# Moving the weight pass of a ternary transformer layer: w1 and w3 sums to GpSimd's queue in single pieces, w2 quantization out of the attention loop

**Trace summary.** How to read it: one execution, slowest core, us unless ns; L and a number is a source line. 1 busy time by engine, 2 the same in 40 slices (tenths; PEclk the granted TensorE clock), 3 DMA queues, 4 the chain that set the end, 5 groups by cost and what they waited for, 6 DMA issues and landing times.

```text
span 3090.5 us, 19125 instructions; the slowest of 8 cores (3078.0 to 3090.7 us)
## 1 busy us (share of the span) xinstructions
PE 1651.6 (53%) x6824; PEld 707.7 (23%) x6824; DVE 792.0 (26%) x1147; ACT 1022.3 (33%) x886; POOL 16.4 (1%) x34
## 2 busy tenths in 40 slices
PE   0492544200044445444431587888888766788760
PEld 0140211100011112211110333333333322333330
DVE  0020000000023332333335544444444430000013
ACT  0332323433487778777715100000000000110125
POOL 0000000000000000000000000000000000000000
PEclk9996766555566666666755799999999987888885
DMA  9748655445432212222030533333333332111102
GB/s 220 191 166 221 193 183 191 161 185 204 168 137 110 110 73 92 110 110 106 27 123 0 203 110 119 113 123 120 112 122 110 111 129 91 55 52 40 55 19 109
DMA packets 42928, 376.50 MB, mean 122 GB/s; under 512 B 3926, under 2 KB 4182, under 8 KB 6870
## 3 DMA queue, kind: packets, MB, share of 16 engines
q1 hardware_dynamic: 38134, 350.13, 30.8%
q0 software_dynamic: 4704, 25.17, 4.8%
HBM read 361.13 MB, written 39.32 MB: 130 GB/s over the span
## 4 chain that ended last, share of the span: by engine, by line
DMA 36%; ACT 24%; PE 17%; DVE 13%; issue 8%; SPq 0%; DVEq 0%; ACTq 0%
DMA af<-w_sb 31%; PE pH L901 11%; ACT L475 9%; ACT af L328 7%; DVE ab L750 6%; DVE ab L747 3%; ACT ab L475 3%; DMA ab<-w2qs 3%; ACT L328 2%; PE psR L443 1%; PE psR L460 1%; PE pH L787 1%; PE pH L703 1%; PE psO L450 1%; DVE af L601 1%
## 5 line engine op out<-in xcount | busy, mean ns | idle before, releaser
L787 PE MATMUL pH<-ab 128*128 128x512 bf16 x2752 | 640.5, 395 | 147.3 <-DVE ab L759 108.7
L443 PE MATMUL psR<-ab 128*128 128x512 bf16 (+3 forms) x384 | 129.1, 394 | 635.1 <-DVE ab L498 634.3
L787 PEld LDWEIGHTS pH<-ab 128*128 128x128 bf16 x2752 | 273.6, 101 | 513.9 <-issue 225.7
L901 PE MATMUL pH<-ab 128*128 128x512 bf16 x1376 | 334.8, 410 | 101.2 <-DMA ab<-w2qs 101.2
L475 ACT ACT_TABLE_LOAD x256 | 328.4, 1283 | 138.8 <-PE psA L422 117.8
L801 ACT ACTIVATE af<-pH,af 128x1024 f32<-128x1024 f32 x43 | 47.9, 1115 | 705.5 <-DVE ab L759 698.7
L328 ACT ACT_TABLE_LOAD x46 | 59.0, 1283 | 569.3 <-DMA af<-w_sb 569.3
L498 DVE TENSOR_TENSOR ab<-ab 128x128 bf16<-128x128 bf16 x256 | 55.8, 223 | 720.5 <-ACT ab L475 720.5
L328 ACT ACTIVATE af<-af 128x6144 f32<-128x6144 f32 (+2 forms) x46 | 229.5, 4990 | 0.5
L747 DVE TENSOR_SCALAR ab<-af 128x2048 bf16<-128x2048 f32 x86 | 110.6, 1286 | 401.0 <-DMA af<-w_sb 401.0
L901 PEld LDWEIGHTS pH<-ab 128*128 128x128 bf16 x1376 | 142.0, 104 | 290.3 <-issue 151.7
(11 more groups left out here) (97 smaller groups left out, 1141.6 us busy)
## 6 DMA issues: line engine op xcount, KB each, us to landing
af<-w_sb SPq DMA_DIRECT2D x88, 1024.0 KB, 4.9
af<-w_sb SPq DMA_DIRECT2D x32, 2752.0 KB, 12.0
af<-w_sb SPq DMA_DIRECT2D x28, 3072.0 KB, 10.3
w2qs<-ab SPq DMA_DIRECT2D x16, 1376.0 KB, 5.6
ab<-w2qs SPq DMA_DIRECT2D x16, 1376.0 KB, 5.9
ab<-xkvT POOLq DMA_DIRECT2D x8, 1024.0 KB, 49.3
ab<-wq_sb POOLq DMA_DIRECT2D x16, 512.0 KB, 9.5
af<-xq SPq DMA_DIRECT2D x8, 1024.0 KB, 15.7
```

Source lines behind the costliest of these rows:

```text
L443: tensor.matmul(psR[:, b2 * 512:b2 * 512 + n2], ones128, abf(A_PT + OFF[kc] + b2 * 512, n2), start=(kc == 0), stop=stop)
L787: last = tensor.matmul(ps[:, b2 * 512:(b2 + 1) * 512], lhs, abf(A_XKV + ec * 1024 + b2 * 512, 512), start=(ec == 0), stop=(ec == NEC - 1))
L901: last = tensor.matmul(ps[:, b2 * 512:(b2 + 1) * 512], lhs, abf(A_G + hc * 1024 + b2 * 512, 512), start=(hc == 0), stop=(hc == NHC - 1))
```

**Timings so far.**

| | us |
|---|---|
| Median of 2 runs | 3091.63 (3088.01 to 3095.24) |
| The profiled execution, its time | 3093.21 |
| Its span, slowest core | 3090.7 |
| Spans of the 8 cores | 3078.0 to 3090.7 |
| PE busy | 1651.6 |
| ACT busy | 1022.3 |
| DVE busy | 792.0 |

**Task.**

```python
def _L0_attn_ref(x, Wq, bq, Wk, bk, Wv, bv):
    q = jnp.einsum('bse,hed->bhsd', x, Wq) + bq[None, :, None, :]
    ...
    scores = jnp.where(causal, -jnp.inf, q @ k.T / sqrt(d))
    attn = jax.nn.softmax(scores, axis=-1)
    ...
def ternary_quant(w):
    s = jnp.mean(jnp.abs(w))
    q = jnp.clip(jnp.round(w / s), -1.0, 1.0) * s
    return w + jax.lax.stop_gradient(q - w)
...
h1 = jnp.einsum('bsd,hd->bsh', x, ternary_quant(w1))
h3 = jnp.einsum('bsd,hd->bsh', x, ternary_quant(w3))
g = jax.nn.silu(h1) * h3
return jnp.einsum('bsh,dh->bsd', g, ternary_quant(w2))
```

**Modification.** The sums of w2 stay on SyncE's queue. Those of w1 and w3 become 86 pieces of 1 MB, loaded by GpSimd's queue behind its wq loads, into two buffers with a semaphore each, so that the sum of a piece waits for that piece alone. They stay in ScalarE's program ahead of attention. The quantization of w2 is cut in halves of a piece, with two staging buffers of its own (2752 columns each), and its VectorE instructions now all stand ahead of the attention loop. The small matmuls that make w2's threshold move up before head 7 of the query projection.

```diff
+        ab2_pieces = [("w1", hc) for hc in range(NHC)] + [("w3", hc) for hc in range(NHC)]
+        NAB2 = len(ab2_pieces)
         def p_abs_sync(sync):
             W(sync, "ld", LD_CONSTS)
-            for i, p in enumerate(abs_pieces):
+            for i in range(NEC):
                 if i >= 2:
                     W(sync, "fS", i - 1)
...
+        def p_ab2_gp(gpsimd):
+            W(gpsimd, "fS", FS_PRE)
+            for j in range(NAB2):
+                w, hc = ab2_pieces[j]
+                dsrc = d_w1 if w == "w1" else d_w3
+                if j >= 2:
+                    W(gpsimd, "fS", FS_PRE + j - 1)
+                INC(gpsimd.dma_start(out=aff(F_AB2 + (j % 2) * 2048, 2048),
+                                     in_=dsrc[hc]), "la" if j % 2 == 0 else "lb", 16)
+        on("gpsimd", p_ab2_gp)
+
+        def p_ab2_scalar(scalar):
+            for j in range(NAB2):
+                W(scalar, "la" if j % 2 == 0 else "lb", 16 * (j // 2 + 1))
+                buf = aff(F_AB2 + (j % 2) * 2048, 2048)
+                INC(scalar.activation(buf, buf, AF.Abs,
+                                      accum_out=aff(F_PAR + NEC + j, 1)), "fS", 1)
+        on("scalar", p_ab2_scalar)
...
         def p_w2p_sync(sync):
             for ec in range(NEC):
...
                 if ec >= 1:
-                    W(sync, "fq", FQ_MF + 2 * ec)
+                    W(sync, "fq", FQ_MF + 2 * (2 * ec))
                     w2p_ld[("out", ec - 1)] = INC(
                         sync.dma_start(out=d_w2q[ec - 1], in_=abf(A_W2QS, HIDP)),
                         "ld", 16)
+                for half in range(2):
+                    q = ec * 2 + half
+                    if q < 2:
+                        W(sync, "fS", NEC)
+                    else:
+                        W(sync, "fq", FQ_MF + 2 * (q - 1))
+                    w2p_ld[("in", q)] = INC(
+                        sync.dma_start(out=aff(F_QIN + (q % 2) * HHALF, HHALF),
+                                       in_=d_w2[ec][:, half * HHALF:
+                                                    (half + 1) * HHALF]), "ld", 16)
...
-        def emit_w2p_quant(ec):
...
+        def p_w2p_vec(vector):
+            W(vector, "fq", FQ_MF)
+            W(vector, "pm", 24)
+            for q in range(2 * NEC):
+                ec, half = divmod(q, 2)
+                W(vector, "ld", w2p_ld[("in", 2 * (q // 2) + 1)])
+                st = aff(F_QIN + (q % 2) * HHALF, HHALF)
+                qq = abf(A_W2QS + half * HHALF, HHALF)
...
+        on("vector", p_w2p_vec)
...
         for idx in range(256):
             p_att_vector_idx(idx)
-            h, kc = divmod(idx, 16)
-            if kc == 9:
-                emit_w2p_quant(h)
```

More of the change, by code:

```diff
@@ L65 @@
 F_PAR = 14768
+F_QIN = 4528
+F_AB2 = 432
 F_W1S = 432
@@ L104, in _build_nc @@
         sems = {}
-        for name in ["ld", "lg", "st", "lc", "fT", "fS", "fV",
+        for name in ["ld", "lg", "la", "lb", "st", "lc", "fT", "fS", "fV",
                      "sc", "ex", "mk", "av", "rev", "rc", "oev",
@@ L259, in _build_nc, with emit_mini_finalize, p_mini_v1, p_mini_t1 @@
         on("gpsimd", p_gp2)
+        _mini = {}
+        def emit_mini_finalize():
+            def p_mini_v1(vector):
+                W(vector, "fS", NEC)
+                INC(vector.reduce_sum(aff(F_MF + 3, 1), aff(F_PAR + 0, NEC), AX.X),
+                    "fq", 1)
+            on("vector", p_mini_v1)
+            def p_mini_t1(tensor):
+                W(tensor, "pe", 31)
+                W(tensor, "fq", 1)
+                INC(tensor.matmul(psR[0:1, 0:1], onescol, aff(F_MF + 3, 1),
+                                  start=True, stop=True), "fT", 1)
+            on("tensor", p_mini_t1)
+            FT_MF1 = cnt["fT"]
+            def p_mini_v2(vector):
+                W(vector, "fT", FT_MF1)
+                INC(vector.tensor_scalar(af[0:1, F_MF:F_MF + 1], psR[0:1, 0:1],
+                                         WCNT, None, ALU.mult), "fq", 1)
+            on("vector", p_mini_v2)
+            def p_mini_t2(tensor):
+                W(tensor, "fq", 2)
+                INC(tensor.matmul(psR[:, 4:5], onesrow[:, 0:128],
+                                  af[0:1, F_MF:F_MF + 1], start=True, stop=True),
+                    "fT", 1)
+            on("tensor", p_mini_t2)
+            FT_MF2 = cnt["fT"]
+            _mini["FT_MF2"] = FT_MF2
+            def p_mini_v3(vector):
+                W(vector, "fT", FT_MF2)
+                vector.tensor_copy(aff(F_MF + 1, 1), psR[:, 4:5])
+                INC(vector.tensor_scalar(aff(F_MF + 2, 1), psR[:, 4:5], -1.0, None,
+                                         ALU.mult), "fq", 1)
+            on("vector", p_mini_v3)
+            pass
+            return cnt["fq"]
+        FQ_MF = 3
         for h in range(HH):
+            if h == 7:
+                emit_mini_finalize()
             ps = psQK[unit[0] % 4]
@@ L267, in mm @@
                     W(tensor, "lg", LG_XQ + 16 * min(h + 2, HH))
+                    if h == 10:
+                        W(tensor, "fq", FQ_MF)
                     last = None
@@ L287, in _build_nc, with sfun @@
         NUNITS = unit[0]
[L289 to L310, removed]
+        ab2_pieces = [("w1", hc) for hc in range(NHC)] +                      [("w3", hc) for hc in range(NHC)]
+        NAB2 = len(ab2_pieces)
         def p_abs_sync(sync):
             W(sync, "ld", LD_CONSTS)
-            for i, p in enumerate(abs_pieces):
+            for i in range(NEC):
                 if i >= 2:
                     W(sync, "fS", i - 1)
-                INC(sync.dma_start(out=aff(F_ABS + (i % 2) * 6144, _abs_cols(p)),
-                                   in_=_abs_src(p)), "ld", 16)
+                INC(sync.dma_start(out=aff(F_ABS + (i % 2) * 6144, HIDP),
+                                   in_=d_w2[i]), "ld", 16)
         on("sync", p_abs_sync)
[L321 to L327, removed]
+        for i in range(NEC):
+            def sfun(scalar, i=i):
+                W(scalar, "ld", LD_CONSTS + 16 * min(i + 2, NEC))
+                buf = aff(F_ABS + (i % 2) * 6144, HIDP)
                 INC(scalar.activation(buf, buf, AF.Abs,
@@ L330, in emit_abs_scalar @@
             on("scalar", sfun)
-        for i in range(NPRE):
-            emit_abs_scalar(i)
         FS_PRE = cnt["fS"]
[L336 to L370, removed]
+        def p_ab2_gp(gpsimd):
[7 more added lines that the diff above has]
+                                     in_=dsrc[hc]), "la" if j % 2 == 0 else "lb", 16)
@@ L372, in _build_nc @@
+        on("gpsimd", p_ab2_gp)
[6 more added lines that the diff above has]
+        on("scalar", p_ab2_scalar)
         w2p_ld = {}
+        HHALF = HIDP // 2
         def p_w2p_sync(sync):
             for ec in range(NEC):
[L376 to L379, removed]
@@ L380, in p_w2p_sync @@
-                w2p_ld[("in", ec)] = INC(
-                    sync.dma_start(out=aff(F_ABS + (ec % 2) * 6144, HIDP),
-                                   in_=d_w2[ec]), "ld", 16)
                 if ec >= 1:
-                    W(sync, "fq", FQ_MF + 2 * ec)
+                    W(sync, "fq", FQ_MF + 2 * (2 * ec))
                     w2p_ld[("out", ec - 1)] = INC(
@@ L387, in p_w2p_sync @@
                         "ld", 16)
-            W(sync, "fq", FQ_MF + 2 * NEC)
+                for half in range(2):
[8 more added lines that the diff above has]
+                                                    (half + 1) * HHALF]), "ld", 16)
+            W(sync, "fq", FQ_MF + 2 * (2 * NEC))
             w2p_ld[("out", NEC - 1)] = INC(
@@ L406, in vfun @@
                                                 ALU.is_lt, ALU.subtract), "fq", 1)
-            on("vector", vfun)
+        on("vector", p_w2p_vec)
         def p_att_tensor(tensor):
@@ L484, in _build_nc @@
             p_att_scalar_idx(idx)
-            h, kc = divmod(idx, 16)
-            if kc == 7 and NPRE + h < NABS:
-                emit_abs_scalar(NPRE + h)
-        FS_ABS = cnt["fS"]
+        FS_ABS = FS_PRE + NAB2
         def p_att_vector_idx(idx):
@@ L504, in vfun @@
                         "rev", 1)
-                    W(vector, "fT", FT_MF2 + h + 1)
+                    W(vector, "fT", _mini["FT_MF2"] + h + 1)
                     last = None
@@ L521, in p_fin_vector @@
             W(vector, "fS", FS_ABS)
-            vector.reduce_sum(aff(F_P3 + 0, 1), aff(F_PAR + NEC, NW1P), AX.X)
-            vector.reduce_sum(aff(F_P3 + 1, 1), aff(F_PAR + NEC + NW1P, NW1P), AX.X)
+            vector.reduce_sum(aff(F_P3 + 0, 1), aff(F_PAR + NEC, NHC), AX.X)
+            vector.reduce_sum(aff(F_P3 + 1, 1), aff(F_PAR + NEC + NHC, NHC), AX.X)
             INC(vector.reduce_sum(aff(F_P3 + 2, 1), aff(F_PAR + 0, NEC), AX.X),
```

**Outcome.** Change in run time: +2.8%.

| | before | after |
|---|---|---|
| Median of the runs | 3091.69 us (10 runs) | 3177.09 us (11 runs) |
| Ratio | | 1.0277, 95% interval 1.0243 to 1.0311 |
| Slowest core of the profiled execution | core 0, 3090.7 us | core 1, 3178.0 us |
| Spans of the 8 cores | 3078.0 to 3090.7 us | 3133.3 to 3178.0 us |

The kernel became 2.8% slower. In some executions, whatever the kernel, one half of the chip or both run slower, so the ratios compare undisturbed executions alone (a median can hold a disturbed one), and of the run with early sums, whose profiled execution was disturbed in part, only the undisturbed core 2 is read.

A forecast was written before the change was run, and what follows sets the result against it. It took transfers to bound the weight pass ahead of attention, and ScalarE to bound attention: 3091.6 + 125 (later attention) - 112 (faster attention) = about 3105, plus 10 for issue and tail, 3115 us; range 3040 to 3190.

The forecast's parts named there:

- the later start of attention: Weight pass: with w2's quantization wholly ahead, attention starts near 980 us instead of 855, 125 us later.
- the gain: Attention: without w2's quantization on VectorE, ScalarE no longer idles 7.02 us a head; sixteen heads give 112 us back.
- the 10 us that it had added for GpSimd's issue and a tail: Added to the sum of about 3105 us: GpSimd's issue of the loads and the slower stream's tail, 10 us.
- The start of the late sums: Weight pass: w1 and w3 sums start after the last wq load, which should move from 529.5 to about 495 us.
- the rate of the two streams together: Weight pass: 157 MB at 80 to 90% of about 390 GB/s, 450 to 500 us, about 11 us a cycle.
- The 9 us that the forecast gave a pair alone: Weight pass: two 1 MB pieces without w2 traffic take 9 us (landing, table load, sum, issue); 43 cycles are 387 us.
- The strongest way to the other side: Weight pass: queues overlap better, cycle stays 9 us, attention starts at 885, time 3010 us; faster by over 2%: 0.17.

The follow-up runs named there:

- the run with early sums: The changed kernel with the two streams' queues exchanged and w1 and w3 loads right behind the w2 sums; 3133.61 us, ratio 1.0094.

**Why the prediction was wrong.**

The forecast was 3115 us, 23 us more than before, and the kernel took 3177, 85 us more. The time lies inside the stated range, 3040 to 3190 us, near its upper end. The main cause of the outcome: attention's first exponential waits for the whole weight pass, and the change put all of its later part, 157 MB (90 MB of w1 and w3 and 45 MB of w2 read, 22 MB of w2 written), into the stretch between the end of the projection and attention, where TensorE is idle. There the two streams share the transfers and together moved only 283 GB/s. Before, the sums of w1 and w3 began at 361.6 us beside the projection, and the 67 MB of w2 moved during attention. Attention starts 194 us later (1052.2 for 857.9 us) and gets only 108 us back. Of the 62 us by which the forecast was too low, the later start of attention is 69 (194 for 125), the gain 4 (108 for 112) and the rest of the kernel 1, less the 10 us that it had added for GpSimd's issue and a tail: 64 us by the profiled executions, which differ by 2 us more than the medians.

**The gain was right.** The forecast was that attention without the quantization on VectorE gives back 16 times 7 us, 112 us. Measured: from 688.0 to 579.8 us, 108 us. ScalarE's waits for scores fell from 135 to 26 us. What follows attention didn't move (1.2 us).

**The start of the late sums was right.** It was put near 495 us, and the last wq load, behind which they stand on GpSimd's queue, goes out at 500.8 us. (The forecast took the sum that starts at 849 us for the last one; a piece of 1 MB follows it at 855.9 us, so attention began at 857.9 and not at 855 us in the kernel before. That is 3 us.)

**The step that failed is the rate of the two streams together.** The forecast took a saturated rate of 390 GB/s from the landings of 1 and 3 MB loads, and 80 to 90% of it, so 450 to 500 us for 157 MB, and about 11 us for a pair of sums. The 80 to 90% had no row behind it. The slowest core moved 283 GB/s, 73% of 390, at a DMA share of 0.88. From the first late load at 501 us to the last sum at 1052 us it is 551 us, and a pair took 12.7 us. 390 GB/s came from loads that had the path nearly to themselves: in the sum stage of the kernel before, the engines moved 188 GB/s at a share of 0.47, 400 at full share; with two streams it is 283 / 0.88 = 322 at full share. Either stream alone is nearer to 400: the small pieces without the quantization 236 GB/s at a share of 0.66, which is 358, and the quantization's loads and stores, when the sums are done early, 183 GB/s at 0.47, which is 389. So a rate read from one load at a time was too high for two streams at once, and the stores by themselves don't explain it. Which part of the path slows down, the core's own engines or the memory that all eight cores read at once, was not tried.

**That it was the bytes of w2, and nothing in the hand-over, was shown by taking them away.** With the quantization still on VectorE ahead of attention but its w2 transfers left out, a pair took 8.3 us and the kernel 3016 us. With the quantization back in attention a pair took 8.8 us and the kernel 3138 us. The 9 us that the forecast gave a pair alone were nearly right, by luck in part: a load landed in 5.6 to 6.3 us in these two kernels and not in 4.9, and a sum needed 2.1 us and not 3.3, since the table load that the forecast charged to each piece wasn't there. With the two queues exchanged, the ratio to before stayed at 1.027 (1.020 to 1.033). The Trainium skill says the same on the page "DMA: Bandwidth & Descriptors", in "Issuing engines are not separate DMA queues": transfers of all issuing engines end up on the same 16 DMA engines and interleave. The trace agrees: 294 GB/s at a share of 0.89 with the queues exchanged, and 282 to 304 at 0.88 without. The same page, under "Bandwidth", gives each of two cores that stream at once from one memory domain about 358 GB/s; an estimate from that page is 157 MB / 358 = 439 us. The slowest core here moved 283, so the measurement decides: less than the page's figure.

**How the loss divides.** Four kernels with the small pieces differ in when the sums of w1 and w3 start and where the quantization stands:

| kernel | us | ratio to before |
|---|---|---|
| before | 3092 to 3097 | 1 |
| small pieces, sums right behind w2's, quantization in attention | 2965 | 0.954 |
| sums behind the last wq load, quantization in attention | 3138 | 1.012 |
| small pieces, sums right behind w2's, quantization ahead of attention | 3134 | 1.009 |
| sums behind the last wq load, quantization ahead (the change) | 3177 | 1.028 |

The small pieces bring 131 us (2965 for 3096.5 in the same comparison). A piece has a semaphore and a buffer of its own, so its sum no longer waits for the next piece to land. In the kernel before, a landing of some 10 us and a sum of 6.8 us with its table load mostly followed each other, 17 us for 3 MB; now it is 8.7 us for 2 MB, and w1 and w3 take 371 us instead of 494. The 86 small sums also have 29 table loads fewer than the 30 large ones, 37 us of ScalarE's time; the two were not tried apart.

What the two other parts cost depends on which comes first. The late start costs 173 us when the quantization is in attention (3138 for 2965): ScalarE idles 181 us and the transfers are down to 38 and 65 GB/s, while loads that need nothing of the projection stand behind wq loads that do. With the quantization ahead of attention it costs only 44 us (3177 for 3134), because the w2 stream then ends last. The quantization ahead of attention costs 39 us net with the late start (3177 for 3138: it delays attention by about 156 us, 1052 for 896, and gives about 115 back, 580 us of attention instead of 695), and 168 us with the early one (3134 for 2965). So from the changed kernel either part undone alone gives back about 40 us, and both together 212; neither is the larger price by itself. (The two kernels with early sums also have the two streams' queues exchanged, which in the changed kernel made no difference clear of noise. By the ratios the four prices are 180, 57, 48 and 171 us, and the intervals of the ratios are 10 to 22 us wide on either side.) The forecast counted the late start as a date to add to, and had no price for the stretch in which the transfers idle.

**The strongest way to the other side** was a pair at 9 us beside the w2 stream, attention at 885 us and a time of 3010 us. That is about what came out with the w2 transfers left out (a pair at 8.3 us, attention at 871 us on core 2, a median of 3016 us). With them a pair took 12.7 us, so the condition didn't hold.

**An edge of the same cause.** With the sums started early but the quantization kept ahead of attention the kernel took 3134 us. The sums ended at 777 us on core 2, but the w2 stream, which loads, quantizes and stores a piece in turn, needs 23 us a piece even alone, and ended at 972 us. It had begun only at 550 us, behind the projection's outputs in VectorE's program, though the threshold that it needs was ready at 397 us in the changed kernel.

**What to carry to other kernels.**

Before moving work from under a long stage to ahead of it, add its bytes to those already there and divide by a rate measured with all streams running; a landing time of a single load gave too high a rate here. Look first at what stands ahead of the moved work, in a queue and in an engine's program: it is tied to waits that are not its own, and here that cost the loads 173 us with the other part undone. Measure the parts of a change apart and together, since a good part (here the small pieces with their own semaphores, 4.6% faster with the other two undone) can be hidden under bad ones, and two bad ones can hide each other: each undone alone gave back 40 us, both 212.

**What the runs showed that was not expected.**

ScalarE's table loads seem to go by how the program is cut, and not by the function alone. Before, 46 sums of absolute values, each written as a section of its own, have 46 table loads of 1.283 us. After, the 86 sums of w1 and w3 stand in one section and have one:

```profile
L374 ACT ACT_TABLE_LOAD  x1: 1283/1283/1283, 510.2 to 510.2; - x1
```

The forecast had charged one to each. Attention has 256 for 256 exponentials, 328.4 us on the chain that limits it, in every kernel of this study. That the sections are the reason was not tried by itself. The Trainium skill, on the page "ScalarE: Activation LUTs", in "Table sets: the hidden batching unit", ties loads to a change of the function's set; here one stands before every exponential, with no other function between most of them.

Cores don't share the rate evenly. Over the same stretch of the weight pass after, core 1 moved 282 GB/s and core 2, below, 304, both at a share of 0.88:

```profile
520.00:1000.00 480.00, 5.78 (x27) 2.27 (x24) 141.99 (x61) 158.11 (x158) 48.70 (x79) 0.51 0.88 304
```

The last sum ended at about 1047 to 1053 us on cores 0, 1, 4 and 5 and at about 1015 to 1024 us on the others. With the quantization put back it was cores 0 and 1 that were early (851 to 857 us against 885 to 896). That spread is most of the 45 us between the spans of the cores after, and it is the slowest that counts. Which cores fall behind changes from one execution to the next (in another of the changed kernel, cores 2 and 3 took 3179 and 3187 us and cores 4 and 5 took 3137 and 3142). Why they do stays open.
